# Reading the expert numbers of eight tiles with one register load, without a test of each

**Profile.** How to read it: one execution, slowest core, us unless ns; L and a number is a source line. 1 busy time by engine, 2 the same in 40 slices (tenths; PEclk the granted TensorE clock), 3 DMA queues, 4 the chain that set the end, 5 groups by cost and what they waited for, 6 DMA issues and landing times. The chain is left out here.

```text
span 2305.4 us, 39708 instructions
## 1 busy us (share of the span) xinstructions
PE 1601.7 (69%) x10654; PEld 1262.7 (55%) x10654; DVE 1159.9 (50%) x3504; ACT 967.2 (42%) x2134; POOL 832.6 (36%) x994
## 2 busy tenths in 40 slices
PE   3049914999924888640793699748999248888882
PEld 2049913889913777530693377534777235555561
DVE  6112256542265777640224766684566674334463
ACT  0014412743314778510341566535666124454540
POOL 1755514855514111027452100003221077605446
PEclk9999965999956999855897799958999559999996
DMA  4748721237622333112322354103342223434422
GB/s 168 295 122 233 216 82 51 72 95 219 193 81 81 87 90 90 27 33 85 95 81 84 102 150 134 30 1 106 93 119 56 91 88 99 139 93 126 123 86 62
DMA packets 208639, 246.44 MB, mean 107 GB/s; under 512 B 34560, under 2 KB 166928, under 8 KB 207312
## 3 DMA queue, kind: packets, MB, share of 16 engines
q1 hardware_dynamic: 187088, 199.20, 30.3%
q0 software_dynamic: 21376, 45.13, 5.9%
HBM read 150.12 MB, written 94.10 MB: 106 GB/s over the span
## 5 line engine op out<-in xcount | busy, mean ns | idle before, releaser
L973 POOL DMA_INDIRECT out_rows<-m_yr,ids x220 | 211.3, 960 | 236.2 <-DVE ids L1157 188.3
L1100 ACT ACTIVATE m_hf<-m_psu,m_b 128x256 f32<-128x256 f32 x284 | 116.7, 470 | 346.4 <-PE m_psu L1042 346.4
L563 POOL DMA_INDIRECT in_rows<-Y,sent_to x192 | 204.2, 1064 | 128.3 <-issue 56.7
L1055 PEld LDWEIGHTS m_psy<-m_raw,m_hf 128*128 128x128 f32 x1760 | 213.4, 192 | 5.5
L2784 DVE TENSOR_REDUCE a_mx<-a_pss 128x4 f32<-128x512 f32 x256 | 170.1, 686 | 87.0 <-PE a_pss L2593 86.9
L1055 PE MATMUL m_psy<-m_raw,m_hf 128*128 128x128 f32 x1760 | 213.8, 275 | 0.0
L1042 PE MATMUL m_psu<-m_xt,m_raw 128*128 128x256 f32 x880 | 212.0, 385 | 2.2 <-DVE m_xt L1146 1.2
L1390 POOL DMA_INDIRECT m_got<-out_rows,sent_to x128 | 124.0, 969 | 169.5 <-DMA out_rows<-m_yr 92.8
L1029 PE MATMUL m_pst<-ident,select 128*128 128x128 f32 x220 | 43.2, 279 | 186.7 <-DMA select<-in_rows 184.9
L1042 PEld LDWEIGHTS m_psu<-m_xt,m_raw 128*128 128x128 f32 x880 | 161.2, 193 | 20.8 <-issue 3.1
L2722 ACT ACTIVATE Y<-a_psx 128x512 f32<-128x512 f32 x256 | 151.2, 597 | 38.9 <-PE a_psx L2609 27.7
(11 more groups left out here) (350 smaller groups left out, 3620.9 us busy)
## 6 DMA issues: line engine op xcount, KB each, us to landing
m_raw<-in_L0f_w SPq DMA_DIRECT2D x41, 512.0 KB, 3.7
m_raw<-in_L0x_w SPq DMA_DIRECT2D x39, 512.0 KB
a_ring<-mov_rows SPq DMA_DIRECT2D x576, 32.0 KB
a_stat<-stat_rows SPq DMA_DIRECT2D x72, 256.0 KB, 4.2
select<-in_rows SPq DMA_DIRECT2D x110, 136.0 KB
n_got<-out_rows SPq DMA_DIRECT2D x24, 512.0 KB, 4.0
m_xr<-in_rows SPq DMA_DIRECT2D x96, 128.0 KB
out_rows<-m_yr SPq DMA_DIRECT2D x96, 128.0 KB, 1.9
```

The source lines that it names most:

```text
L563: pool.indirect_dma_start(k.in_rows[:], bass.IndirectOffsetOnAxis(ap=k.sent_to[:, j, i:i + 1], axis=0), rows[:, i], None).then_inc(sem, 16)
L973: pool.indirect_dma_start(k.out_rows[:], bass.IndirectOffsetOnAxis(ap=k.ids[:, n:n + 1], axis=0), yr[:, b % OUT, i], None).then_inc(y_out[ ...
L1055: last = pe.matmul(psy[b % 2][:, D * i:D * i + D], hf[:, b % 2, f * B + D * i:f * B + D * i + D], raw[:, v, UP + f * D:UP + f * D + D], st ...
L1100: last = act.activation(hf[:, b % 2, part], psu[b % 2][:, part], func, bias=b1[:, v, f:f + 1])
```

**Timings so far.**

| | us |
|---|---|
| time, median of 3 runs | 2309.89 (2307.71 to 2336.45) |
| the profiled execution's own time | 2307.17 |
| its span, first to last instruction | 2305.4 |

**Reference program.**

```python
scores = softmax(flat @ router_w.T + router_bias)
topk_scores, topk_idx = top_k(scores, 4)
h = silu(einsum('nd,ehd->neh', flat, gate_w)) * einsum('nd,ehd->neh', flat, up_w)
expert_out = einsum('neh,edh->ned', h, down_w)
sel = take_along_axis(expert_out, topk_idx[:, :, None], axis=1)
out = (sel * topk_scores[:, :, None]).sum(axis=1)
out = out + silu(flat @ sgate_w.T) * (flat @ sup_w.T) @ sdown_w.T
```

**Change tried.** TensorE no longer reads one number for each tile. Behind the first product of every eighth tile, and ahead of the first tile, it reads the numbers of the next eight tiles with one register load into eight registers. The test of each number at run time is left out; the reason given is that VectorE limits the numbers (line 1636, which is unchanged). The separate call for tile 96 is gone: its numbers are read behind the first product of tile 95, ahead of the drain of the first half. All other instructions stay.

```diff
+    TOGETHER = 8
...
-            def expert_number(n):
-                expert[n] = pe.value_load(k.expert_of[0:1, n:n + 1], min_val=0, max_val=E - 1)
+            def expert_numbers(n):
+
+                if n % TOGETHER == 0 and n < 2 * NT:
+                    _, numbers = nc.values_load_multi_w_load_instructions(
+                        k.expert_of[0:1, n:n + TOGETHER], (mybir.EngineType.PE,), min_val=0, max_val=E - 1,
+                        skip_runtime_bounds_check_because="VectorE limits them to 0 to E - 1")
+                    expert.update(zip(range(n, n + TOGETHER), numbers))
...
                     pe.matmul(psg[n % 2], xt[:, n % 2], wres[:, bass.ds(expert[n] * WC, UP)], start=True, stop=True) \
                         .then_inc(product.sem, 1)
-                    if (n + 1) % NT:
-                        expert_number(n + 1)
+                    expert_numbers(n + 1)
...
-            expert_number(0)
+            expert_numbers(0)
             tile_steps(0, NT, one)
-            expert_number(NT)
             tile_steps(NT, 2 * NT, one)
```

**Outcome.** The edit saved 3.5% of the run time.

The changed kernel takes 2237.4 us in the median (2232.9 to 2238.4) against 2311.6 beside it: a ratio of 0.965, with a 95% interval of 0.958 to 0.972. It is faster. The time lies inside the range, and almost exactly at rival 2 (2236.7); the likeliest case (2257.0) was 20 us too slow, and its own range (2245 to 2266) was missed.

The account below looks back on a forecast made before the run. TensorE's sequencer, stalled by each tile's register load and test, was taken as the bound. From 2307.17 us, 76.5 came off for faster tiles and 26.3 was added for 22 loads of eight: 2257.0 us, range 2230 to 2290.

Parts of the forecast that it names:

- rival 2: TensorE's load of eight numbers: one read serves all eight, 0.50 us a load, 2236.7 us for the kernel; chance 0.28.
- the likeliest case: Whole kernel: tiles at 1.005 us, each load of eight numbers 1.42 us, giving 2257.0 us; chance 0.38.
- The sequencer of TensorE was the bound: Tile loop before the change: TensorE's register load and test, not its array, set the tile time of 1.445 us.
- The chain over VectorE is the next bound: Tile loop after the change: VectorE multiplies ahead of its copy, so two tiles need at least 2.01 us; gain 76.5 us.
- What a load costs: Even tile stretches: a load behind the first product adds its length less 0.225 us, here 1.195 us, 26.3 for 22.
- The price of the load of eight: TensorE's register load: 0.296 us plus 0.16 for each of seven further numbers, 1.42 us.
- Rival 3: Second half of the tile loop: late VectorE row adds lengthen the chain to 1.18 us a tile, 15 us more, 2272; chance 0.08.
- Rival 4: TensorE in the tile loop: the granted clock falls at each load, losing 1.46 us a load, 32 us; chance 0.06.
- Hidden transfers, the tail: GpSimd's scatters and gathers around the tile loop: transfers stay hidden, and last second product to end keeps its length.
- The heads and drains: Starts and ends of both halves: two loads and the first tiles after them count as zero, 3 us either way.
- VectorE's copy as what S waits for: Tile loop after the change: the profile's waits must name VectorE's copy as what TensorE's second product waits for.

**Why the prediction was right, and where it was not.**

- *The sequencer of TensorE was the bound.* Right: VectorE's order alone changed nothing before (251.52 us), and without the tests the tile time fell.
- *The chain over VectorE is the next bound, 1.005 us a tile.* Right: 1.58 + 0.43 = 2.01 us for two tiles stands in the timeline, and with the copy first the tile falls to 0.875.
- *What a load costs: its length less 0.225 us.* Right for one stop of 0.592: (182.90 - 174 x 1.005) / 22 = 0.365, and 0.592 - 0.225 is 0.367. It falls short where several loads follow one another (1.91 against 1.55 at three, with the clock at 1.00), and where the clock falls behind the stop.
- *The price of the load of eight, 1.42 us.* Wrong, and it is the step that failed. I took the middle between a register write (29 ns) and a whole load (296 ns) for each further number, because no row was nearer to either. The load took 0.592. The term of the sum was 22 x 1.195 = 26.3 us and measured 22 x 0.365 = 8.0: 18.3 us of the 18.7 us between the forecast (2257.0) and the profiled execution (2238.32). That the rest is so small is luck: 4.4 us from the heads and drains, which the sum had at zero, stand against a loop that began 3.9 us later in this execution. Rival 2's 0.50 was near in size; its picture, one read that serves all eight at 0.029 us for each further number, is not shown, since from four numbers on each costs 0.07 to 0.08. The Trainium skill's "Runtime: NRT & Kernel Launch", section "Instruction fetch mechanics", with about 200 ns for each register filled (the page has such loads come from HBM), lay further off, at 1.70 us and 2263: here, from SBUF, eight, sixteen and thirty-two numbers come to 0.07 to 0.08 us each. The floor of about 600 ns in the Trainium skill's "DMA: Bandwidth & Descriptors", section "Latency and other measured facts", gave the estimate nearest of all (2239), but by accident: one number takes 0.300 us and four take 0.334, so there is no such floor here.
- *Rival 3, row adds in the chain of the second half.* It did not come: both halves take 91.45 us.
- *Rival 4, the clock falls at each load.* Not at 0.592 us, where it stays at 1.00, but behind longer stops it does fall. I had put it at 1.46 us a fall; with five loads it is about 1.8 x 22 / 20 = 2.0, and with thirty-two numbers (3.87 - 2.2) x 4 / 3 = 2.2, so the price was somewhat low.
- *Hidden transfers, the tail.* Right: 94.5 us against 94.4 from the last first product to the end.
- *The heads and drains, set to zero (3 us either way).* They gave 4.4 us, a little more.
- *VectorE's copy as what S waits for.* The row reads "issue" instead; only the reordering showed that it was VectorE's order.
- *What I did not see:* the prediction lists 168 loads and 192 tests as one thing removed. In the order that VectorE had, the tests alone are worth all of it, and the gathered load, the part that most of the working is about, nothing.

**What to carry to other kernels.**

A run-time test of a number on TensorE's own queue can cost more than the loading of the number: where something upstream limits the number already, look at what stands between two matmuls on the sequencer, and at how much of it the running matmul covers. What a load costs depends on the bound of the moment: while VectorE's order set the tile time, a load of one number in every tile cost 0.05 us, so that gathering gained nothing; once the array set it, gathering gained, but beyond some length it turns small pieces into long bare stops, and these cost more than their length, since the granted clock can fall behind them. Once one engine's stall is gone, look for the next chain at once: here the order of two VectorE instructions was worth another 20 us with eight numbers a load, and nothing before.

**What the hardware showed that I had not expected.**

- A register load of two numbers (0.536 us) takes longer than one of four (0.334) and nearly as long as one of eight (0.592).
- The granted clock halved behind most single stops of some 3 us (14 of 22 with tests, 20 of 22 with five loads) in a stage that otherwise ran at 2.4 GHz; in the stretch shown it stayed at 1.2 GHz for three tiles (5.13 us) in which the array was busy throughout.
- A load whose registers no instruction uses is not in the program that runs: 24 loads in the trace where the kernel has 72, and again where it has 120.
